# First pair's residual ahead of its transposes, its normalisation on ScalarE, and the bulk loads in another order

### Which function is being tuned?

```python
def _wkv(time_decay, time_first, k, v): ...   # decayed running sums over 256 tokens, numerator / denominator

def _L0_ffn_ref(x1, ...):
    w_up = dequant4bit(w_up_q, w_up_scale).T           # 512 -> 2048, 4-bit codes in int32, a scale per 64
    y1 = x1 @ w_up + b_up + x1 @ w_up_lora_a @ w_up_lora_b
    x2 = jax.nn.relu(y1)
    w_down = dequant4bit(w_down_q, w_down_scale).T     # 2048 -> 512
    return x2 @ w_down + b_down + x2 @ w_down_lora_a @ w_down_lora_b

x = x + _wkv(time_decay, time_first, _layernorm(x), ctx_2048)    # x, ctx: 16 x 256 x 512, float32
x = x + _L0_ffn_ref(_layernorm(x), ...)
```

### Which lines change?

1. First pair: GpSimd subtracts the attention's output from x in channel-major form (`residual`) before TensorE transposes, so TensorE turns x1 and not y. VectorE takes its statistics from PSUM; ScalarE normalises from PSUM with a scale and a shift that GpSimd works out in two more small operations. VectorE's subtraction and normalisation are gone. x is loaded once, channel-major, in two halves; the token-major load is gone.
2. In the pass of the first half, TensorE does `down` before the transposes at tiles 8 to 10, and the transposes of x1 stand at tile 8 where those of y stood at tile 7.
3. The third pair's statistics (`stats1(3)`) move from VectorE's pass of the first half (tile 9) to that of the second: one half after the attention's channel tile 1, the other ahead of `deviate`. Their tokens land in `bc`, two at a time.
4. Writing the statistics (`send_row`) and reading them back (`spread`) are separate, with two weight loads between them for the second pair. Other bulk loads stand at other places of the queue.

```diff
+            def load_half(a, js, c):
+                cols = columns(js)
+                sp.dma_start(x_even[:, c, cols], xc[0, c, :, cols]).then_inc(x_half[a], 16)
...
             load_weights(2)
+            for c in range(KT):
+                load_half(0, FIRST, c)
             load_weights(3)
-            for j in FIRST:
-                load_x(0, j)
             for q in range(1, CUTS):
                 load_cols(q)
-            sp.wait_ge(rows_done, 2)
-            for j in SECOND:
-                load_x(0, j)
...
-            for c in range(KT):
-                load_channels(0, 0, c)
             load_v(1, SECOND, 0)
             load_weights(6)
+            load_v(1, SECOND, 1)
             load_weights(7)
-            load_v(1, SECOND, 1)
+            for c in range(KT):
+                load_half(1, SECOND, c)
+            load_weights(8)
+            load_weights(9)
             for j in ALL:
                 load_tokens(1, j, tokens1[j])
-            load_weights(8)
-            load_weights(9)
             load_v(1, SECOND, 2)
             for n in range(10, 12):
                 load_weights(n)
-            for c in range(KT):
-                load_z(1, c, z1[c])
+            load_z(1, 0, z1[0])
+            load_z(1, 1, z1[1])
             for n in range(12, 15):
                 load_weights(n)
+            load_z(1, 2, z1[2])
+            load_z(1, 3, z1[3])
             load_v(1, SECOND, 3)
-            for n in range(15, 18):
-                load_weights(n)
-            sp.wait_ge(bn1_done, 2 * JT)
-            for j in ALL:
-                load_tokens(2, j, tokens2[j])
-            for n in range(18, 20):
+            for n in range(15, 19):
                 load_weights(n)
             sp.wait_ge(nt_done, KT)
+            send_row(1)
+            for n in range(19, 21):
+                load_weights(n)
             spread(1, bc_of(1))
-            for n in range(20, 26):
+            for n in range(21, 26):
                 load_weights(n)
...
+            sp.wait_ge(wt_done, 2 * HT)
+            for j in (0, 1):
+                load_tokens(2, j, tokens2[j])
             load_v(2, ALL, 2)
-            sp.wait_ge(wt_done, 2 * HT)
+            sp.wait_ge(bn1_done, 2 * JT + 2)
+            for j in (2, 3):
+                load_tokens(2, j, tokens2[j])
+            load_v(2, ALL, 3)
+            send_row(2)
             spread(2, bc[:])
-            load_v(2, ALL, 3)
...
                 if i in (1, 3, 5, 7):
                     wkv(1, SECOND, i // 2)
                 hidden_lo(0, FIRST, i)
+                if i in (1, 3, 5, 7):
+                    residual(1, SECOND, i // 2)
                 if n < 2 * HT:
                     weight_scale(n + 1)
-                if i in (0, 2, 4, 6):
-                    residual(0, FIRST, i // 2)
...
+            def norm(u, js, bank):
+                act.wait_ge(ln2_done, u + 1)
+                for j in js:
+                    nc.scalar.activation(xin[:, j, :], bank[j % 2][:], ACT.Identity, bias=shift2[:, j:j + 1],
+                                         scale=rstd2[:, j:j + 1]).then_inc(n_done, 1)
...
-                        nc.vector.tensor_tensor(xin[:, j, :], xin[:, j, :], bank[j % 2][:],
-                                                ALU.subtract).then_inc(x1_done, 1)
...
+                for j in js:
+                    dve.wait_ge(yt_done, done + j + 1)
+                    nc.vector.bn_stats(st2[:, j, :], bank[j % 2][:]).then_inc(bn2_done, 1)
...
                 sum_low(u)
+                if is_first:
+                    stats1(3, ALL, tokens2[2:], range(2, 4))
                 for c in range(KT):
                     deviate(u, par, c)
...
                 x1(2, 1, c - 1, True)
+                if c == 1:
+                    stats1(3, ALL, tokens2[:2], range(0, 2))
...
+                if i >= 2:
+                    down(0, FIRST, i - 2)
+                if i == 8:
+                    pe.wait_ge(res_done, 2 * KT)
+                    pe.wait_ge(den_done, 2 * KT)
+                    turn_x1(2)
+                    turn_x1(3)
                 if i == 9:
                     turn_n(1, SECOND, 0, turn[0])
                     turn_n(1, SECOND, 1, turn[1])
...
-                if i >= 2:
-                    down(0, FIRST, i - 2)
-                if i == 7:
-                    pe.wait_ge(wkv_done, 2 * KT)
-                    pe.wait_ge(den_done, 2 * KT)
-                    turn_y(2)
-                    turn_y(3)
```

More of the change, by code:

```diff
@@ L132, in build @@
         with ExitStack() as before:
-            up_hi_place = before.enter_context(nc.sbuf_tensor("up_hi_place", [P, KT, HID], F32))
+            before.enter_context(nc.sbuf_tensor("up_hi_place", [P, KT, HID], F32))
             up_lo_place = before.enter_context(nc.sbuf_tensor("up_lo_place", [P, KT, HID], F32))
@@ L182, in build @@
         tokens1 = [dn_hi_place[:, HT - 2 * JT + j, :] for j in ALL]
-        tokens2 = [up_hi_place[:, j, HID - CUT:] for j in ALL]
+        tokens2 = [bc[:, j % 2, :] for j in ALL]
         z1 = [dn_hi_place[:, HT - JT + c, :] for c in range(KT)]
@@ L194, in build @@
         neg1 = sb("neg1", [P, JT])
+        neg2 = sb("neg2", [P, JT])
+        shift2 = sb("shift2", [P, JT])
         vin = sb("vin", [P, 2, PAIR])
@@ L239, in build @@
         x_mix = [sem(f"x_mix{j}") for j in range(JT)]
-        x_in = [sem(f"x_in{j}") for j in range(JT)]
+        x_half = [sem(f"x_half{a}") for a in range(2)]
         x_ch = [sem(f"x_ch{c}") for c in range(KT)]
@@ L292, in build @@
         yt_done = sem("yt_done")
-        x1_done = sem("x1_done")
         bn2_done = sem("bn2_done")
@@ L345, in load_mix @@
                 sp.dma_start(mix[:, j, :], xt[q, j]).then_inc(x_mix[j], 16)
-            def load_x(q, j):
-                sp.dma_start(xin[:, j, :], xt[q, j]).then_inc(x_in[j], 16)
+            def load_half(a, js, c):
+                cols = columns(js)
+                sp.dma_start(x_even[:, c, cols], xc[0, c, :, cols]).then_inc(x_half[a], 16)
             def load_tokens(q, j, place):
@@ L357, in load_z, with send_row @@
                 sp.dma_start(place, xc[q, c]).then_inc(z_ch[c], 16)
+            def send_row(q):
+                sp.wait_ge(ln1_done, q + 2)
+                sp.dma_start(stat_row[q, 0], ln_row[:]).then_inc(row_out, 16)
             def spread(q, place):
                 w = q - 1
-                sp.wait_ge(ln1_done, q + 2)
-                sp.dma_start(stat_row[q, 0], ln_row[:]).then_inc(row_out, 16)
                 sp.wait_ge(row_out, 16 * w + 16)
@@ L390, in _ @@
             load_weights(2)
+            for c in range(KT):
+                load_half(0, FIRST, c)
             load_weights(3)
-            for j in FIRST:
-                load_x(0, j)
             for q in range(1, CUTS):
                 load_cols(q)
-            sp.wait_ge(rows_done, 2)
-            for j in SECOND:
-                load_x(0, j)
             sp.dma_start(bias_up[:], b_up).then_inc(bias_up_in, 16)
             sp.dma_start(bias_dn[:], b_dn).then_inc(bias_dn_in, 16)
+            load_v(0, FIRST, 2)
             load_weights(4)
-            load_v(0, FIRST, 2)
+            load_v(0, FIRST, 3)
             load_weights(5)
-            load_v(0, FIRST, 3)
-            for c in range(KT):
-                load_channels(0, 0, c)
             load_v(1, SECOND, 0)
             load_weights(6)
+            load_v(1, SECOND, 1)
             load_weights(7)
-            load_v(1, SECOND, 1)
+            for c in range(KT):
+                load_half(1, SECOND, c)
+            load_weights(8)
+            load_weights(9)
             for j in ALL:
                 load_tokens(1, j, tokens1[j])
-            load_weights(8)
-            load_weights(9)
             load_v(1, SECOND, 2)
@@ L470, in pair @@
                 if stats:
+                    send_row(p + 2)
                     spread(p + 2, bc[:])
@@ L516, in ln2 @@
                 nc.gpsimd.tensor_tensor(var2[:, a:b], mv2[:, a:b, 1], eps[:, a:b], ALU.add).then_inc(ln2_step, 1)
-                pool.wait_ge(ln2_step, u + 1)
-                nc.gpsimd.tensor_tensor(rstd2[:, a:b], var2[:, a:b], half[:, a:b], ALU.pow).then_inc(ln2_done, 1)
+                nc.gpsimd.tensor_scalar(neg2[:, a:b], mv2[:, a:b, 0], -1.0, None, ALU.mult).then_inc(ln2_step, 1)
+                pool.wait_ge(ln2_step, 3 * u + 2)
+                nc.gpsimd.tensor_tensor(rstd2[:, a:b], var2[:, a:b], half[:, a:b], ALU.pow).then_inc(ln2_step, 1)
+                pool.wait_ge(ln2_step, 3 * u + 3)
+                nc.gpsimd.tensor_tensor(shift2[:, a:b], neg2[:, a:b], rstd2[:, a:b], ALU.mult).then_inc(ln2_done, 1)
             def wkv(u, js, c):
@@ L530, in residual @@
             def residual(u, js, c):
-                pool.wait_ge(x_ch[c], 16)
+                pool.wait_ge(x_half[u], 16 * KT)
                 pool.wait_ge(wkv_done, KT * u + c + 1)
@@ L582, in _ @@
             weight_scale(2)
+            residual(0, FIRST, 0)
             wkv(0, FIRST, 1)
```

(41 more changed lines are left out.)

### What did one profiled run look like?

How to read it: one execution, slowest core, us unless ns; L and a number is a source line. 1 busy time by engine, 2 the same in 40 slices (tenths; PEclk the granted TensorE clock), 3 DMA queues, 4 the chain that set the end, 5 groups by cost and what they waited for, 6 DMA issues and landing times.

```text
span 819.6 us, 10872 instructions
## 1 busy us (share of the span) xinstructions
PE 767.4 (94%) x3708; PEld 636.2 (78%) x3708; DVE 554.3 (68%) x742; ACT 332.5 (41%) x584; POOL 330.5 (40%) x293
## 2 busy tenths in 40 slices
PE   2487779899999999999999999999999999999998
PEld 2387778898888888888888888888888888888886
DVE  6878579968985699558884799469974799530001
ACT  4576464454334432434434433434343433432221
POOL 4468565434542264316432264117332443212221
PEclk9999899999999999999999999999999999999999
DMA  8555322005300520023300530043100500010001
GB/s 242 164 168 171 84 86 78 1 2 180 103 1 1 180 75 28 0 69 110 103 0 0 179 103 0 0 131 98 53 0 9 183 13 0 0 51 1 1 2 51
DMA packets 34606, 55.73 MB, mean 68 GB/s; under 512 B 8112, under 2 KB 9136, under 8 KB 34576
## 3 DMA queue, kind: packets, MB, share of 16 engines
q1 hardware_dynamic: 34576, 55.37, 21.8%
HBM read 46.94 MB, written 8.42 MB: 68 GB/s over the span
## 4 chain that ended last, share of the span: by engine, by line
PE 82%; DVE 9%; issue 3%; ACT 2%; DMA 2%; POOL 1%; SPq 0%; DVEq 0%; POOLq 0%; ACTq 0%
PE y L1415 13%; PE y L1418 13%; PE y L1417 13%; PE acc L1433 13%; PE acc L1435 13%; PE acc L1434 13%; DVE past L1003 2%; DVE den L1048 1%; DVE mix L1060 1%; DVE den L1025 1%; DVE kv L1016 1%; DVE den L1046 1%; DMA scratch<-ln_row 1%; DMA wq_up<-in_q_up 1%; DMA x_odd<-in_lora_rows 1%
## 5 line engine op out<-in xcount | busy, mean ns | idle before, releaser
L553 POOL TENSOR_TENSOR h_lo<-relu,h_hi 128x512 fp32r<-128x512 f32 (+1 forms) x137 | 179.6, 1311 | 370.1 <-ACT relu L778 349.7
L772 ACT ACTIVATE h_hi<-y,bias_up 128x512 fp32r<-128x512 f32 (+1 forms) x144 | 92.0, 639 | 322.1 <-PE y L1418 321.6
L1415 PE MATMUL y<-n_hi,up_hi 128*128 128x512 f32 (+1 forms) x576 | 214.6, 373 | 3.4 <-ACT relu L778 3.3
L1418 PE MATMUL y<-n_hi,up_lo 128*128 128x512 f32 (+1 forms) x576 | 213.9, 371 | 0.0
L1417 PE MATMUL y<-n_lo,up_hi 128*128 128x512 f32 (+1 forms) x576 | 213.8, 371 | 0.0
L1433 PE MATMUL acc<-h_hi,dn_hi 128*128 128x512 f32 (+1 forms) x576 | 213.4, 371 | 0.2 <-POOL h_lo L553 0.2
L1435 PE MATMUL acc<-h_lo,dn_hi 128*128 128x512 f32 (+1 forms) x576 | 212.6, 369 | 0.0
L1434 PE MATMUL acc<-h_hi,dn_lo 128*128 128x512 f32 (+1 forms) x576 | 212.3, 369 | 0.0
L1415 PEld LDWEIGHTS y<-n_hi,up_hi 128*128 128x128 f32 x576 | 109.5, 190 | 24.5 <-ACT relu L778 4.0
L1417 PEld LDWEIGHTS y<-n_lo,up_hi 128*128 128x128 f32 x576 | 109.3, 190 | 20.7
L1418 PEld LDWEIGHTS y<-n_hi,up_lo 128*128 128x128 f32 x576 | 109.2, 190 | 20.7
(11 more groups left out here) (138 smaller groups left out, 741.9 us busy)
## 6 DMA issues: line engine op xcount, KB each, us to landing
vin<-in_ctx_t SPq DMA_DIRECT2D x28, 256.0 KB, 4.9
mix<-in_x_t SPq DMA_DIRECT2D x24, 256.0 KB, 3.3
wq_up<-in_q_up SPq DMA_DIRECT2D x16, 256.0 KB, 2.9
wq_dn<-in_q_dn SPq DMA_DIRECT2D x16, 256.0 KB, 3.3
x_even<-in_x_t SPq DMA_DIRECT2D x16, 256.0 KB, 3.5
x_odd<-in_x_t SPq DMA_DIRECT2D x16, 256.0 KB, 3.4
out<-x_even SPq DMA_DIRECT2D x16, 256.0 KB, 5.2
out<-x_odd SPq DMA_DIRECT2D x16, 256.0 KB, 5.5
```

Of the source, the lines that this page charges most:

```text
L553: nc.gpsimd.tensor_tensor(h_lo[s][:, part], relu[:, relu_columns(js, i)], h_hi[s][:, part].bitcast(F32), ALU.subtract).then_inc(hlo_done, 1)
L772: nc.scalar.activation(h_hi[s][:, part], y1[i % 2][:, cols], ACT.Relu, bias=bias_up[:, i:i + 1]).then_inc(hhi_done, 1)
L1415: nc.tensor.matmul(y1[i % 2][:, cols], up_hi[:, k, cut], n_hi[:, k, cols], start=(k == 0), stop=False)
L1418: last = nc.tensor.matmul(y1[i % 2][:, cols], up_lo[:, k, cut], n_hi[:, k, cols], start=False, stop=(k == KT - 1))
```

### How fast was the old version?

| | |
|---|---|
| median of 3 runs | 822.31 us (820.02 to 823.39) |
| the profiled execution's own time | 821.58 us |
| its span | 819.6 us |
| TensorE busy | 767.4 us, 94% |
| VectorE busy | 554.3 us, 68% |
| ScalarE busy | 332.5 us, 41% |
| GpSimd busy | 330.5 us, 40% |

### Faster or slower?

The kernel now needs 1.2% less time.

| | before | after |
|---|---|---|
| median | 821.16 us (4 runs, 818.9 to 823.39) | 811.26 us (4 runs, 811.1 to 812.2) |
| ratio | | 0.9882, 95% interval 0.9858 to 0.9906 |
| span of the profiled execution | 819.6 us | 809.5 us |
| mean granted clock of TensorE | 0.993 | 1.000 |

A forecast was written before the change was run, and what follows sets the result against it. TensorE is always busy from 185 us, so only the front, above all its waits at 80 to 112 us, could move. About 11 us gained less 1.8 and 2.5 gave 6.7 us: 815.6 us, range 809 to 822.

The forecast's parts named there:

- its three waits: TensorE's waits of 4.1, 3.4 and 2.3 us at 80 to 112 us: shrinking them gains 8.3 us.
- the reason given first for the largest wait: SyncE sends the statistics row (4.4 us) and waits for it before issuing the codes GpSimd needs for the last attention tile.
- The first wait: At 80 to 112 us: loads between sending and reading back, and transposes a tile later behind `down`, remove all 4.1 us.
- The second and third waits: At 80 to 112 us: without VectorE's subtraction and with `down` ahead, 1.5 of 3.4 us stays; the third closes, 2.3 us.
- The clock: At 80 to 112 us the clock's shortfall is 5 us of TensorE's time; half, 2.5 us, is given back.
- VectorE was to take back 1.8 us: At 125 to 165 us: half the moved statistics, 1.3 us, and 0.5 us of small steps precede the sum releasing `mean`.
- GpSimd's odd tiles: `wkv` and `residual` together add 0.7 us in each of four tiles where TensorE awaits scaled weights: 2.5 us lost.
- In the front, to 40 us: At 20 to 40 us GpSimd's extra residual and shift about cancel the subtraction saved.

### Why was the forecast right, and where its steps were off?

The forecast was 815.6 us, in a range of 809 to 822; measured were 811.26 us against 821.16 before. It was right in sign. The gain came out at 9.9 us where 6.7 were forecast, 3.2 us more; the rest of the 4.3 us between the two times is that the kernel before had a median of 822.31 us when the forecast was made. The place was right, the stretch at 80 to 112 us, and its three waits shrank nearly as forecast, by 7.7 us against 8.3; the reason given first for the largest wait was not the main one, and three terms were mis-sized.

**The main cause is TensorE's order in the pass of the first half.** Its program is one fixed sequence, and before, two kinds of transposes that need late results of other engines stood ahead of work that was ready: those of the attention's output at hidden tile 7 (a wait of 4.13 us), and those of the normalised tokens at tiles 9 and 10 (3.41 and 2.27 us). The change moved the first one tile later and put `down` ahead of all of them. With the order alone changed in the kernel before, the time was 812.96 us; with the order alone undone in the kernel after, it was 820.7 us, all of the gain lost. The Trainium skill, in "Trainium Architecture — The Big Picture", section "Inside one NeuronCore", says that each engine has its own stream of instructions and meets the others only at semaphores; the traces agree: in the kernel before, TensorE stood 4.13 us at tile 7 with a weights' unit, scaled 4.7 us earlier (78.85 to 83.59 us), behind the wait.

**The first wait, 4.1 us at tile 7, was to vanish: it did, but the step put first what counted less.** The forecast began with SyncE, which sent a row of statistics and waited for it before it issued the codes of the next weights, and named the later tile second. The split of the queue alone shortened the wait from 4.13 to 2.71 us and the kernel by about 2.3 us (ratio 0.9972). The later tile alone removed it and gave about 5 us (816.51 us), with the codes issued as late as ever; 0.72 us was left in front of the weights. The tile was too early for VectorE too: before, it took the transposes up 5.6 us after they ended, with the order alone changed 0.61 us after.

**The second and third waits, 3.4 and 2.3 us before the transposes of the normalised tokens, were to become 1.5 and 0.** They became 1.77 and 0.31. The step named the freed VectorE (its subtraction and normalisation moved to GpSimd and ScalarE) and `down` ahead together. By the order alone, with VectorE's subtraction and normalisation in place, they fell to 2.00 and 0.39 us. With both on other engines but the old order, they stayed at 3.19 and 1.80; with the attention's transposes a tile later but `down` still behind the others, at 3.38 and 2.26. So nearly all of this was `down`; moving the normalisation to ScalarE is worth some tenths of a microsecond there.

**The clock was mis-sized: 2.5 us counted, about 4.4 came back.** From 80 to 112 us the granted clock was 0.84 before and 1.00 after. The forecast took half of that shortfall as given back. Behind the wait of 4.13 us it was 0.50 from 84 to 88 us, the lower of its two levels, 1.2 GHz, and it fell again behind the one of 2.27 us (0.71 from 104 to 108 us); behind the one of 3.41 us between them it stayed at 1.00 (96 to 104 us). After the change, with no wait above 1.8 us, it stayed at 2.4 GHz in that stretch. The waits became 6.9 us shorter in the pass of the first half, and the pass 11.3 us; the difference, 4.4 us, is put down to the clock, since the busy time at the lower clock accounts for about 4 us of it by an estimate from stretches of 4 us. The Trainium skill says in "TensorE: Matmul & The Clock Gate", section "Loop structure matters more than you think", that the layout of the loop decides whether matmuls run at the full clock, by whether they follow each other without waits. The traces agree for two of the three waits; the one of 3.41 us cost no clock.

**VectorE was to take back 1.8 us in the pass of the second half, where half of the third pair's statistics now stands ahead of the sum that TensorE waits for: it took back 0.2.** From the last `weights` to `mean` TensorE needed 38.99 us before and 39.16 us after, with half of the moved statistics inside (`mean` is TensorE's first product for the next norm). TensorE waited 0.34 us for VectorE's sum, 0.44 before. And the move out of the first half was worth more than this: with the statistics back at their old place the kernel took 814.52 us, and the last `weights` ended 2.2 us later. The forecast saw the cost of their new place but not what their old place cost: ScalarE waited 1.39 us to write weights over the tokens.

**GpSimd's odd tiles, which now hold the attention's and the residual's step together, were to cost 2.5 us: they cost under 1.** The unit of weights that TensorE begins at 77.22 us before starts at 77.73 us after, and at 76.91 and 77.22 us in two other kernels with the same odd tiles (the read-back right behind the sending, and the old order of TensorE), so even this half microsecond is not sure. The waits for GpSimd from 60 to 80 us went from 1.95, 0.88 and 0.46 us to 1.72, 0.76, 0.18 and 1.14 us, 0.5 us more. Over the whole pass, all waits but the three named ones grew from 7.9 to 8.8 us.

In the front, to 40 us, GpSimd's extra work and the subtraction saved were to cancel out, and did: the first `up` starts at 39.95 and 40.04 us. The measured sum is 7.7 us of the three waits and 4.4 of the clock, less 0.9 in the other waits, 0.2 on VectorE and 0.9 that got lost between `mean` (11.0 us earlier) and the end of the span (10.1 us), for which the traces show no wait: from the first `up` of the first whole pair TensorE has no wait in either, and yet it is 634.6 us from there to the end of the span before and 635.3 us after. The cause of that stays open.

### What carries over to other kernels?

In an engine with one fixed order, put what needs another engine's late result behind everything that is ready; look for the idle time before such an instruction and at what stands right behind it. Removing the late engine's delay is worth less than it seems while the order makes the bottleneck wait, and shortening a chain is worth nothing where the order still asks for its end too early: here the rest of the change alone gave 0.6 us, which its interval does not tell from zero. A wait can also cost the clock behind it: three waits of 9.8 us came with about 4.4 us of matmuls at the lower clock, though not behind each of them.

### What did the runs show that was not expected?

The same wait can cost the clock or not. In the pass of the second half every kernel has one wait of 1.8 to 1.9 us for `relu`. Behind 1.90 us before, TensorE went on at the full clock; with the order alone changed, behind 1.90 us, it did not:

```profile
150.00:160.00 10.00, 8.11 (x68) 7.90 (x67) 9.62 (x13) 4.50 (x11) 6.30 (x6) 1.00 0.00 0
```

```profile
145.00:155.00 10.00, 8.10 (x56) 7.89 (x55) 9.33 (x12) 4.72 (x11) 5.58 (x5) 0.83 0.00 0
```

The first is the kernel before, the second the one with the order alone. TensorE's busy times are alike; 56 matmuls instead of 68 were done in the 10 us, and by an estimate 10 x 0.17 = 1.7 us were lost. Over 145 to 165 us the clock was 1.00 in the traces of three kernels (before, after, and the one with the read-back right behind the sending) and 0.91 in the other five. Longer waits do the same: before, the clock fell behind the wait of 2.27 us and not behind the one of 3.41; with the queue's split alone, waits of 3.39 and 2.27 us stood at the same places, and it fell behind the first (0.66 from 96 to 100 us) and not behind the second (1.00 from 104 to 108 us). The Trainium skill tells in "TensorE: Matmul & The Clock Gate", section "What's actually happening", that the monitor which sets the clock is not aligned to the kernel's start, so that the point of change varies; these two stretches agree with that, though each is one execution. It is also a reason to hold differences of 1 to 2 us between two single spans for open.
